# Moving tiles read back from memory in four quarters of the chunks, each with its own semaphore

## The edit

The readback of each block is cut from four DMAs into sixteen: for each quarter of the chunk groups (two of eight groups, that is eight chunks) and each half, one DMA for the firsts and one for the seconds, with the quarter's own semaphore. TensorE waits at chunks 0, 8, 16 and 24 for the quarter that it comes to, in place of one wait for the whole at chunk 0. Ahead of the writes SyncE also waits for the four semaphores of the block before, and increments a semaphore `waited_s` five times.

```diff
-        scattered, spread = s.sem("scattered"), s.sem("spread")
+        scattered, spread = s.sem("scattered"), [s.sem(f"spread{p}") for p in range(4)]
...
                 sp.wait_ge(block_kept, 4 * m + 3)
+                sp.sem_inc(waited_s, 1)
+                for pair in range(4):
+                    reach(sp, spread[pair], 64 * m)
+                    sp.sem_inc(waited_s, 1)
                 for part in range(3):
                     sp.dma_start(firsts[:, part], staged[0:KEYS, part, :]).then_inc(scattered, 16)
                 for part in range(3):
                     sp.dma_start(seconds[:, part], staged[KEYS:P, part, :]).then_inc(scattered, 16)
                 sp.wait_ge(scattered, 96 * m + 96)
-                for half in range(2):
-                    sp.dma_start(mov_e[b % 2][0:96, :, half, :],
-                                 firsts[half].rearrange("a i t -> (a i) t").unsqueeze(1).to_broadcast([96, 8, TK])) \
-                        .then_inc(spread, 16)
-                    sp.dma_start(mov_e[b % 2][96:120, :, half, :], seconds.rearrange("g a x t -> (a x) g t")) \
-                        .then_inc(spread, 16)
+                for pair in range(4):
+                    two = slice(2 * pair, 2 * pair + 2)
+                    for half in range(2):
+                        sp.dma_start(mov_e[b % 2][0:96, two, half, :],
+                                     firsts[half].rearrange("a i t -> (a i) t").unsqueeze(1)
+                                     .to_broadcast([96, 2, TK])).then_inc(spread[pair], 16)
+                        sp.dma_start(mov_e[b % 2][96:120, two, half, :],
+                                     seconds[two].rearrange("g a x t -> (a x) g t")).then_inc(spread[pair], 16)
...
-                if c == 0:
-                    pe.wait_ge(spread, 64 * m + 64)
+                if c % 8 == 0:
+                    pe.wait_ge(spread[c // 8], 64 * m + 64)
                 reach(pe, exped, k - 1)
                 nc.tensor.matmul(e_bank[:, c % 2, 0:TK], pick_e[:, c % 2, :], mov_e[b % 2][:, c // 4, c // 2 % 2, :],
                                  start=True, stop=True).then_inc(e_made, 1)
```

More of the change, by code:

```diff
@@ L1413, in memory_attention @@
         wq_in, wo_in = s.sem("wq_in"), s.sem("wo_in")
-        scattered, spread = s.sem("scattered"), s.sem("spread")
+        scattered, spread = s.sem("scattered"), [s.sem(f"spread{p}") for p in range(4)]
         e_made, d_made, exped, masked, used = (s.sem(n) for n in ("e_made", "d_made", "exped", "masked", "used"))
-        waited_v, waited_t, waited_p = s.sem("waited_v"), s.sem("waited_t"), s.sem("waited_p")
+        waited_v, waited_t, waited_p, waited_s = (s.sem(f"waited_{n}") for n in "vtps")
         sims_made, sims_kept, chosen, z_ready = (s.sem(n) for n in ("sims_made", "sims_kept", "chosen", "z_ready"))
```

## The computation

```python
q = (x @ Wq_pk).reshape(b, n, P, HEADS, DIM_KEY).transpose(2, 0, 1, 3, 4)
sim = jnp.einsum('pbnhd,pkhd->pbnhk', q, pk_keys)
scores, idx = jax.lax.top_k(sim, PK_TOPK)
...
score = (scores[0][..., :, None] + scores[1][..., None, :]).reshape(b, n, HEADS, PK_TOPK * PK_TOPK)
final_scores, pk_idx = jax.lax.top_k(score, FINAL_TOPK)
final_indices = jnp.take_along_axis(index, pk_idx, axis=-1)
final_scores = jax.nn.softmax(final_scores, axis=-1)
...
k = jnp.einsum('bnhk,bnhkd->bnhd', kv_scores, keys_table[ind])
v = jnp.einsum('bnhk,bnhkd->bnhd', kv_scores, values_table[ind])
sim = jnp.einsum('bihd,bjhd->bhij', q, k)
...
out = jnp.einsum('bhij,bjhd->bhid', attn, v)
```

## Baseline

| what | value |
|---|---|
| time, median of 3 | 7332.94 us (7330.5 to 7336.52) |
| profiled execution: its own time, span | 7333.96 us, 7332.1 us |
| busy over the span: PE, DVE, ACT, POOL | 5265.4, 5016.7, 2425.5, 1103.9 us |
| the stage of the change: first and last find_e | 2076.8 to 5956.3 us |
| one block of it, 3122 to 3183 us: PE, DVE, ACT busy | 52.52, 42.97, 25.96 us of 61 |
| mean granted clock in that block | 0.92 |
| read back per block, before | 2 x 726.0 KB (firsts) and 2 x 181.5 KB (seconds) |

### Profiler output for the unedited kernel

How to read it: one execution, slowest core, us unless ns; L and a number is a source line. 1 busy time by engine, 2 the same in 40 slices (tenths; PEclk the granted TensorE clock), 3 DMA queues, 4 the chain that set the end, 5 groups by cost and what they waited for, 6 DMA issues and landing times. The chain is left out here.

```text
span 7332.1 us, 106847 instructions
## 1 busy us (share of the span) xinstructions
PE 5265.4 (72%) x31993; PEld 3009.7 (41%) x31993; DVE 5016.7 (68%) x13435; ACT 2425.5 (33%) x5680; POOL 1103.9 (15%) x1112
## 2 busy tenths in 40 slices
PE   2433343344658888888888888888888878877868
PEld 1100013223524344444443444443444448876767
DVE  8798998555567777677676776776677744446653
ACT  3312110000234444444444444444444432223333
POOL 2232330685010000000000000000000000001000
PEclk6555555667679999999999999999999975558979
DMA  0000000000011211211212112112121100000000
GB/s 7 1 0 0 0 14 3 4 4 3 15 37 37 49 37 37 49 37 37 49 37 49 37 37 49 37 37 49 37 49 37 37 20 4 4 7 5 0 10 5
DMA packets 191579, 178.60 MB, mean 24 GB/s; under 512 B 34738, under 2 KB 185204, under 8 KB 190708
## 3 DMA queue, kind: packets, MB, share of 16 engines
q1 hardware_dynamic: 181876, 170.48, 10.6%
q0 software_dynamic: 9216, 2.08, 0.5%
HBM read 147.30 MB, written 25.22 MB: 24 GB/s over the span
## 5 line engine op out<-in xcount | busy, mean ns | idle before, releaser
L1571 PE MATMUL me_kv<-me_weight,me_table 128*128 128x484 f32 x4096 | 2163.8, 611 | 0.0
L1843 DVE SCALAR_TENSOR_TENSOR me_weight<-me_d_bank,me_raw 128x484 f32<-128x484 f32 x2048 | 1345.6, 657 | 1150.6 <-PE me_d_bank L1562 889.1
L1743 ACT ACTIVATE me_raw<-me_e_bank 128x484 f32<-128x484 f32 x2048 | 1173.8, 573 | 1848.8 <-PE me_e_bank L1554 1839.1
L1554 PE MATMUL me_e_bank<-me_mov_e,me_pick_e 120*128 120x484 bf16 x2048 | 794.9, 388 | 558.4 <-DMA me_mov_e<-me_seconds 558.1
L1571 PEld LDWEIGHTS me_kv<-me_weight,me_table 128*128 128x128 f32 x4096 | 743.5, 200 | 258.8 <-issue 70.0
L1562 PE MATMUL me_d_bank<-me_mov_d,me_pick_d 128*128 128x484 bf16 x2048 | 789.2, 385 | 0.4 <-DVE me_weight L1843 0.3
L1554 PEld LDWEIGHTS me_e_bank<-me_mov_e,me_pick_e 120*128 120x128 bf16 x2048 | 205.5, 100 | 1068.1 <-issue 780.0
L605 PE MATMUL ma_banks<-ma_bc_parts,ma_pick 96*128 96x484 bf16 x512 | 229.0, 603 | 489.9 <-DVE ma_state L764 414.6
L1525 POOL TENSOR_TENSOR me_shift<-me_lowest,me_log_total 121x4 f32<-121x4 f32 x64 | 12.9, 202 | 3505.1 <-DVE me_src_d L1864 3505.1
L1562 PEld LDWEIGHTS me_d_bank<-me_mov_d,me_pick_d 128*128 128x128 bf16 x2048 | 209.2, 102 | 653.5 <-issue 498.6
L1131 PE MATMUL gw_sums<-gw_spread,gw_row_hot 128*121 128x320 f32 x576 | 198.0, 511 | 278.6 <-DVE gw_spread L1180 278.6
(11 more groups left out here) (635 smaller groups left out, 8601.0 us busy)
## 6 DMA issues: line engine op xcount, KB each, us to landing
me_mov_e<-me_firsts SPq DMA_DIRECT2D x128, 726.0 KB
me_mov_e<-me_seconds SPq DMA_DIRECT2D x128, 181.5 KB
me_table<-in_memory SPq DMA_DIRECT2D x32, 512.0 KB, 3.9
me_firsts<-me_staged SPq DMA_DIRECT2D x192, 60.5 KB
me_seconds<-me_staged SPq DMA_DIRECT2D x192, 60.5 KB
gw_src_rows<-src_table,gw_src_at POOLq DMA_INDIRECT x144, 2.4
gw_dst_rows<-dst_table,gw_dst_at POOLq DMA_INDIRECT x144, 2.3
gt_dst_i<-in_L_ffn_edge_index SPq DMA_DIRECT2D x1, 1024.0 KB, 5.3
```

The costliest lines, as they stand in the source:

```text
L1554: nc.tensor.matmul(e_bank[:, c % 2, 0:TK], pick_e[:, c % 2, :], mov_e[b % 2][:, c // 4, c // 2 % 2, :], start=True, stop=True).then_inc(e_ ...
L1571: ins = nc.tensor.matmul(kv[:, b % 2, 0:TK], table[:, c, :], weight[:, c % 4, :], start=(c == 0), stop=(c == CHUNKS - 1))
L1743: nc.scalar.activation(raw[:, c % 4, :], e_bank[:, c % 2, 0:TK], ACT.Exp).then_inc(exped, 1)
L1843: nc.vector.scalar_tensor_tensor(out=weight[:, c % 4, :], in0=d_bank[:, c % 2, 0:TK], scalar=15.5, in1=raw[:, c % 4, :], op0=ALU.is_le, op ...
```

## Expected

TensorE was taken to set the time in the attention over the memory, waiting for each block's readback. 64 x (6.7 us gap + 2.8 us clock) = 608 us off 7333 gave 6725, say 6730 us, range 6640 to 6890.

## On the chip

The edit saved 6.5% of the run time.

The kernel after took 6857.39 us, the median of four runs (6854.14 to 6866.38), against 7331.72 us for the kernel before on the same chip: ratio 0.9354, 95% interval 0.9338 to 0.937, so 474 us or 6.5% faster. The profiled execution has a span of 6853.1 us. The time between the first and the last find_e of the stage shrank from 3879.9 us (2076.8 to 5956.7) to 3398.4 us; what lies outside kept its time (3452.2 and 3454.7 us of the two spans).

What follows compares the result with a forecast made beforehand.

Steps and rivals of the forecast that it cites:

- The main cause: Attention over the memory: each block's first find_e waits 8.45 us for the whole readback, though eight chunks need one quarter.
- The restart time: First quarter lands about 3.9 us after the first issue, plus 0.3 us semaphore work: find_e at 3097.8 instead of 3104.47.
- The gap: TensorE's wait before each block's first find_e shrinks by 6.7 us, in each of 64 blocks.
- The clock: After each block's gap: under 2 us idle should not lower TensorE's clock, saving 2.8 us a block.
- VectorE as the next limit: VectorE bounds the chunks behind the restart, so most but not all of 3 us comes back: 2.8 us.
- The rival, later transfers delaying the first quarter: Readback queue: interleaved service lands the first quarter near the end, gap stays, 7400 us; slower given 0.05.
- Extra issues: Within the rival, readback issues: sixteen transfers instead of four add about 1 us a block.

## Looking back

### Why the prediction was right in direction and range, and where its sum was too large

The prediction said: TensorE waits 8.5 us a block for the whole readback, though its first eight chunks need one quarter; with four transfers awaited instead of all, it restarts 6.7 us sooner, keeps its full clock for 2.8 us more, and the kernel takes 6730 us (6640 to 6890). It took 6857 us, 474 us less than before where 602 were forecast. Below, find_e is the matmul that opens each chunk and reads the tile which the readback brings; the first of a block is the one that waits.

**The main cause: right.** The gain comes from starting on the first quarter while the rest still lands. TensorE's wait for the readback fell from 558.1 to 153.4 us over 64 blocks. With the same sixteen transfers but one wait for all of them, the kernel took 7280 us; with the readback left out behind the first block it took 6646 us. The change took 474 of the 682 us between the kernel before and that end of the scale.

**The restart time: right to 0.1 us.** It was read from a table piece of 512 KB that landed 3.9 us after its issue, plus 0.3 us for semaphores: find_e 4.2 us after the first issue. The median was 4.32 us.

**The gap: 1.8 us forecast, 2.26 us in the median.** The prediction set its 0.3 us for the semaphore work of SyncE between the issue and find_e. That work stands ahead of the writes that go before the readback, and so it pushes the whole chain: from the first write to the first readback issue it took 7.76 us before and after, but that issue, 2.51 us ahead of the point where TensorE runs dry before, stood 2.10 us ahead of it after. With two semaphores waited for ahead of the writes in place of four it stood 2.22 us ahead. The term was 64 x 6.7 = 429 us, and 405 us was measured.

**The clock: the step that failed.** The prediction said that a gap this short should not bring the clock down, as it had stood full for about 3.9 us of idleness before. It fell all the same in 36 of 63 blocks, behind gaps of 2.1 us and more, and then after the work had resumed: in one block TensorE stopped at 3076.05, restarted at 3078.44, and the granted clock averaged 0.64 up to 3080 and 0.50, the 1.2 GHz level, from there to 3082. In the other 27 blocks it held at 1.00, behind gaps of 1.8 to 2.45 us. So the same gap went either way. The restart, from the first find_e to the sixth, took 8.2 us at full clock, 9.9 in the blocks with a fall, and 10.5 before. With eight idle matmuls in the gap, which bring find_e only 0.1 us forward, slow blocks went from 37 to 4 and the time to 6798 us: this shows that idleness of about 2 us can be enough, and that the remaining falls cost 60 us. The term was 179 us; 84 us came in; and with no gap at all it would have been 152 us.

The 3.9 us came from the mean clock of a single gap. The same working over all 63 later gaps of the kernel before (a mean of 0.63 to 0.76 over 8.1 to 9.4 us, full clock until the fall and half behind it) puts the fall between 2.2 and 4.4 us after TensorE stopped. One gap could not say how short is short enough. Nor is "under 2 us" safe, as the prediction had it: none of the six gaps under 2 us in the kernel after brought a fall, but with the readback left out, stops of 1.42 and 1.54 us at the start of a head did.

The Trainium skill, page "TensorE: Matmul & The Clock Gate", section "Part 1: The HAM clock gate", says that the gate watches recent activity on a schedule that does not start with the kernel's own work, so that the point of change shifts. The trace agrees: gaps of 2.1 to 2.45 us stand in both kinds of blocks. By the advice of the Trainium skill, same page, section "Why this matters for your kernels", to avoid gaps of over about 3 us, the falls here should not have come; the runs show them behind 2.1 us, and the measurement decides.

**VectorE as the next limit: right not to charge more for it.** Beyond the sixth find_e a block took 41.9 us both before and after, and in the kernel without readback TensorE waits 0.7 us for VectorE in the whole stage.

**The rival, later transfers delaying the first quarter: refuted.** With all sixteen awaited TensorE restarts 9.92 us after the first issue, with four of them awaited after 4.32 us, although the same transfers follow behind. The Trainium skill, page "DMA: Bandwidth & Descriptors", section "Queues, rings and completion order", says that on each DMA engine descriptors are consumed in ring order; by that rule the first quarter is served first, and the trace agrees.

**Extra issues: charged as a cost, in fact a small gain.** The rival put the twelve more issues at 1 us a block. Cutting the transfers while still waiting for all made the kernel 48 us faster (7280 against 7329 us), as the same bytes were in after 9.92 us instead of 10.98. What in the DMA path makes them faster was not tried.

The sum, then: 405 us from the gap against 429, and 84 us from the clock against 179; the two together are 489 us. Between its first and last find_e the stage got 481.5 us shorter, as 6.2 us of the 405 are the shorter wait of the first block, ahead of its find_e. The time fell by 474 us.

### What to carry to other kernels

Where an engine waits once for a tile that it reads piece by piece, give the piece that it reads first its own semaphore and put its transfers first; with two pieces the kernel took 6.3% less, with four 6.5%, and the two intervals overlap. Value the wait by the idle time plus the restart at the low clock, but count the second part as saved only if the idle time that is left is well under 2 us, or filled with matmuls that nobody reads: behind some 0.5 us left the clock held in all 63 blocks, behind about 2.2 us in 27 of 63. Do not read from a single gap how much idleness the clock bears. Semaphore work put ahead of the first step of a chain of transfers moves the whole chain.

### What the runs showed of the hardware that was not expected

- Gaps of 2.1 to 2.8 us of TensorE were followed by a fall of the clock in 36 of 63 blocks, in 35 of them 0.4 to 1.4 us after work had resumed. In the block that restarted at 5371.27 us the granted clock was 1.00 for 1.2 us and 0.50 from 5372.87.
- With about 0.5 us of idleness left, none of the 63 gaps was followed by a fall. Three of these blocks had one later, behind a second stop of 2.1 to 2.8 us.
- At the start of a head TensorE, VectorE and ScalarE can stop together with no releaser in the profile: none for over 1 us in TensorE before the change, 1.6 to 2.0 us three times after it, 4.5 to 6.1 us five times with the last three quarters in four larger transfers. The cause stays open.
- Sixteen transfers of 181.5 and 45.4 KB landed 1.06 us sooner than four of 726.0 and 181.5 KB with the same bytes (TensorE restarted 9.92 against 10.98 us after the first issue, medians).
- The same four transfers landed 0.6 us later in the median (11.56 us) when TensorE ran matmuls during them: 12.09 us in 28 blocks, 10.96 in 35. The cause stays open.
